# Initial states one by one instead of in groups of two, own scans from pair 13, two gated last states

### What is the reference?

```python
delta = softplus(dt_lr @ W_dt.T + dt_bias)          # 2048 x 512
dA    = exp(delta * A[n])                           # n: 16 states
dBu   = delta * Bp[n] * u
h[t]  = dA[t] * h[t-1] + dBu[t]                     # h[0] = 0, along the sequence
y     = sum over n of h * Cp[n]
y     = (y + D_skip * u) * silu(gate)
x     = layernorm(x + y @ W_out.T)
```

### What was edited?

The sums stay in groups of two states, but each state gets its own copy and its own products with one column of `place`: state n's initial value is made once pairs up to `state_to[n]` are summed, that is 7(n + 1) rounded up to an even number, so an even state no longer waits for the odd one behind it. Own scans come after pairs 13 + 7n and 15 + 7n, for states 0 to 14 (the last half of state 14 falls behind the loop). GpSimd's multiply and add take in state 13, and two gated states, 14 and 15, are left for the end. ScalarE makes a state's own decays one state earlier in its order, after the second half of the group's decays.

```diff
@@ -989,7 +989,7 @@
 
     bump = lambda n, s: ctx.enter_context(nc.sbuf_tensor(n, s, F32))
     keep["dskip"] = bump("out_dskip", [P, DB])
-    keep["Cg"] = [bump(f"C_gated{n}", [P, DB, CH]) for n in LAST[1:]]
+    keep["Cg"] = [bump(f"C_gated{n}", [P, DB, CH]) for n in LAST]
     for n, shape in (("w_out", [P, DB, D]), ("wq", [P, DK, D]), ("x_res", [P, LT, D]),
                      ("wq_first", [P, DK, HP, MAX0])):
         keep[n] = nc.alloc_sbuf_tensor_at("out_" + n, shape, F32, offset=AT[n])
@@ -997,7 +997,7 @@
 
 
 OUT_LOADS = 4
-LAST = (NS - 3, NS - 2, NS - 1)
+LAST = (NS - 2, NS - 1)
 
 
 def load_skip(nc, sp, io, keep):
@@ -1040,7 +1040,7 @@
         Bb = at("B_spread", [P, 2, GWIDE, CH], B_AT)
         Cb = at("C_spread", [P, 2, GWIDE, CH], C_AT)
         place = at("place", [P, GWIDE], PLACE_AT)
-        Cg = [at(f"C_gated{LAST[0]}", [P, DB, CH], OWN_BASE)] + keep["Cg"]
+        Cg = keep["Cg"]
         V1, wv = here("V1", [P, KT, H, 2 * HD]), here("wv", [P, DK, D])
         Kg = [here(f"Kg{g}", [ROWS, HG, S2], BF16) for g in range(G)]
         Qg = [here(f"Qg{g}", [ROWS, HG, CH], BF16) for g in range(G)]
@@ -1108,14 +1108,15 @@
         x1, wl = keep["x1"], keep["out_loaded"]
 
         BUNCH = COL_TILES // 2
-        OWN_LAG = 2
+        OWN_LAG = 1
         group_from = [PAIRS * g[0] for g in GROUPS]
         group_to = [PAIRS * (g[-1] + 1) for g in GROUPS]
+        state_to = [-(-PAIRS * (n + 1) // BUNCH) * BUNCH for n in range(NS)]
         tiled = keep["tiled"]
         TURN_AT, USE_AT = 4, 5
 
-        SCANS_AT = [19 + PAIRS * n for n in range(LAST[0])]
-        CUTS_OF = [((0, 2), (2, 4))] * LAST[0] + [((0, 2), (2, 4))] * len(LAST)
+        SCANS_AT = [13 + PAIRS * n for n in range(NS - 1)]
+        CUTS_OF = [((0, 2), (2, 4))] * NS
         SCANS_TO = [0]
         for n in range(NS):
             SCANS_TO.append(SCANS_TO[n] + len(CUTS_OF[n]))
@@ -1254,9 +1255,6 @@
                             [P, len(g), CH])).then_inc(ld[i % 2], 16)
                     if i == 0:
                         for i, n in enumerate(LAST):
-                            if i == 0:
-                                sp.wait_ge(s["y_done"], 1)
-                                sp.wait_ge(s["own_du"], 1)
                             sp.dma_start(Cg[i][:, DB - 1, :], scratch["bcd"][NS + n:NS + n + 1, :].broadcast_to(
                                 [P, CH])).then_inc(s["c_rows"], 16)
                 sp.wait_ge(s["tiled_done"], pairs_of(SPANS * NS - 3))
@@ -1301,11 +1299,11 @@
                         act.activation(dA[:, n % OB, d, 1:], ssm["delta"][:, d, :], ACT.Exp,
                                        scale=A[:, d, n:n + 1]).then_inc(s["step_done"], 1)
 
-                def group_out(g):
-
-                    act.wait_ge(s["summed"], group_to[g])
-                    if g:
-                        act.wait_ge(s["h0_in"], g)
+                def state_sums(n):
+
+                    act.wait_ge(s["summed"], state_to[n])
+                    if n:
+                        act.wait_ge(s["h0_in"], n)
                     act.copy(Hs[:], sum_ps[:]).then_inc(s["group_out"], 1)
 
                 def value_out(t):
@@ -1337,13 +1335,15 @@
                                 act.wait_ge(s["tiled_done"], pairs_of(q - EB))
                             act.activation(E[:, q % EB, d, :], S[:, d, p * SW:(p + 1) * SW], ACT.Exp,
                                            scale=A[:, d, n:n + 1]).then_inc(s["exp_done"], 1)
-                        if p == 0 and n >= OWN_LAG:
+                        if p == 0 and n >= 2 and n % GWIDE == 0:
+                            state_sums(n - 2)
+                        if p == 1 and n >= OWN_LAG:
                             own_step(n - OWN_LAG)
-                    for g in range(len(GROUPS)):
-                        if n == GROUPS[g][-1] + 1:
-                            group_out(g)
+                    if n >= 2 and n % GWIDE == 0:
+                        state_sums(n - 1)
                 for n in range(NS - OWN_LAG, NS):
                     own_step(n)
+                state_sums(NS - 2)
                 zero = keep["ident"][:, 0:1].unsqueeze(2).unsqueeze(3)
                 act.wait_ge(s["exp_done"], EXPS)
                 act.activation(V1[:, :, :, HD:], zero.broadcast_to([P, KT, H, HD]), ACT.Identity,
@@ -1351,7 +1351,7 @@
                 act.wait_ge(s["v1_set"], 1)
                 act.activation(V1[:, :, :, HD:HD + 1], zero.broadcast_to([P, KT, H, 1]), ACT.Identity, scale=0.0,
                                bias=1.0).then_inc(s["v1_set"], 1)
-                group_out(len(GROUPS) - 1)
+                state_sums(NS - 1)
                 act.activation(rt[:, 0:1], keep["ident"][:, 0:1], ACT.Sqrt)
 
                 act.wait_ge(s["row_set"], 1)
@@ -1466,7 +1466,6 @@
                     before(n + OB)
                 n = LAST[0] - 1
                 times_C(n)
-                before(n + OB)
                 pool.wait_ge(s["hc_done"], 2 * (n + 1))
                 pool.tensor_tensor(y[:], y[:], hC[:], ALU.add).then_inc(s["y_done"], 1)
                 pool.wait_ge(s["y_done"], n + 2)
@@ -1522,7 +1521,9 @@
                             pe.wait_ge(s["sum_zero"], 1)
                             pe.wait_ge(pre["bm_set"], 1)
                         elif p == group_from[g]:
-                            pe.wait_ge(s["group_out"], g)
+                            pe.wait_ge(s["group_out"], GWIDE * g)
+                        elif p in state_to[::GWIDE]:
+                            pe.wait_ge(s["group_out"], GWIDE * g + 1)
                         for j in range(2):
                             row = P // COL_TILES * ((2 * p + j) % COL_TILES)
                             mm = pe.matmul(sum_ps[row:row + GWIDE, :], Bm[:, 2 * (p % PAIRS) + j, p // PAIRS, :],
@@ -1530,16 +1531,16 @@
                                            stop=(p >= group_to[g] - BUNCH), skip_group_check=True)
                         mm.then_inc(s["summed"], 1)
 
-                def states_of(g):
-
-                    pe.wait_ge(s["group_out"], g + 1)
-                    if g:
-                        pe.wait_ge(s["h0_done"], GWIDE * g)
+                def state_of(n):
+
+                    pe.wait_ge(s["group_out"], n + 1)
+                    if n:
+                        pe.wait_ge(s["h0_done"], n)
                     else:
                         pe.wait_ge(s["place_loaded"], 16)
-                    lo, k = GROUPS[g][0], len(GROUPS[g])
+                    row = n % GWIDE
                     for d in range(DB):
-                        mm = pe.matmul(h0_ps[:, lo:lo + k, d], Hs[:, d * P:(d + 1) * P], place[:, 0:k], start=True,
+                        mm = pe.matmul(h0_ps[:, n:n + 1, d], Hs[:, d * P:(d + 1) * P], place[:, row:row + 1], start=True,
                                        stop=True)
                     mm.then_inc(s["h0_in"], 1)
 
@@ -1750,9 +1751,9 @@
                         tiled_pair(p)
                     if p > BUNCH and (p + 1) % BUNCH == 0:
                         sum_bunch(p - BUNCH - 1)
-                    for g in range(len(GROUPS)):
-                        if p == group_to[g] + TURN_AT:
-                            states_of(g)
+                    for n in range(NS):
+                        if p == state_to[n] + TURN_AT:
+                            state_of(n)
 
                 pe.wait_ge(s["mult_done"], ALL - 2)
                 pe.wait_ge(wl, 16 * OUT_LOADS)
@@ -1762,7 +1763,7 @@
                 sum_bunch(ALL - BUNCH)
                 pe.wait_ge(s["y_gated"], 1)
                 out_part(y, 0)
-                states_of(len(GROUPS) - 1)
+                state_of(NS - 1)
                 for k in range(1, DB):
                     out_part(y, k)
                 for i, n in enumerate(LAST):
@@ -1808,13 +1809,12 @@
                     dve.tensor_tensor(W[:, p % WB], tiled[p % TB][:], duT[:, 2 * i:2 * i + 2, :], ALU.mult).then_inc(
                         s["mult_done"], 1)
 
-                def state_out(g):
-                    lo, hi = GROUPS[g][0], GROUPS[g][-1] + 1
-                    dve.wait_ge(s["h0_in"], g + 1)
-                    for n in range(lo, hi):
-                        if n >= OB:
-                            dve.wait_ge(s["scan_done"], SCANS_TO[n - OB + 1])
-                        dve.tensor_copy(dBu[:, n % OB, :, 0], h0_ps[:, n, :]).then_inc(s["h0_done"], 1)
+                def state_out(n):
+
+                    dve.wait_ge(s["h0_in"], n + 1)
+                    if n >= OB:
+                        dve.wait_ge(s["scan_done"], SCANS_TO[n - OB + 1])
+                    dve.tensor_copy(dBu[:, n % OB, :, 0], h0_ps[:, n, :]).then_inc(s["h0_done"], 1)
 
                 def own_scan(n, i):
                     lo, hi = CUTS_OF[n][i]
@@ -1893,21 +1893,19 @@
                     if p == 0:
                         dve.wait_ge(pre["k_done"], pre["k_units"])
                         dve.memset(dA[:, :, :, 0:1], 0.0).then_inc(s["start_set"], 1)
```

(18 more changed lines are left out.)

### What does the profiler show before the change?

One profiled execution on the slowest core, in us unless ns is written; L12 is line 12 of the kernel. 1 busy time (PEld: TensorE's weight loads), 2 busy tenths in 40 slices (PEclk: granted clock), 3 DMA queues, 4 the chain that ended last, 5 costly groups with the idle time before them and its releaser, 6 DMA issues.

```text
span 422.9 us, 7286 instructions; the slowest of 8 cores (419.4 to 422.9 us)
## 1 busy us (share of the span) xinstructions
PE 392.5 (93%) x2748; PEld 244.8 (58%) x2748; DVE 354.0 (84%) x405; ACT 310.5 (73%) x469; POOL 158.9 (38%) x124
## 2 busy tenths in 40 slices
PE   4999979858899999999999999999999999999995
PEld 3555434536567666666666666668864555555574
DVE  1996998979788999999999999996579888887344
ACT  2467999968998979797979797840545777777543
POOL 0001070428787666666666666670120000000000
PEclk9999989997999999999999999999999999999999
DMA  6694020424650010101010000499138992000000
GB/s 175 176 274 130 1 92 0 109 41 69 66 112 4 1 51 2 50 2 51 2 42 11 28 23 2 142 154 152 31 84 135 129 225 50 2 2 3 2 0 28
DMA packets 23008, 28.03 MB, mean 66 GB/s; under 512 B 7938, under 2 KB 18531, under 8 KB 22564
## 3 DMA queue, kind: packets, MB, share of 16 engines
q1 hardware_dynamic: 21628, 26.57, 29.2%
q0 software_dynamic: 144, 0.82, 1.2%
q10 hardware_dynamic: 1200, 0.14, 0.2%
HBM read 23.41 MB, written 4.12 MB: 65 GB/s over the span
## 4 chain that ended last, share of the span: by engine, by line
PE 53%; DVE 18%; issue 14%; ACT 10%; DMA 3%; POOL 2%; DVEq 0%; SPq 0%; ACTq 0%; POOLq 0%
PE tiled_ps L1511 9%; DVE weighted L1808 8%; PE in_ps L325 7%; PE pv_ps L1652 6%; PE max_ps L1581 5%; PE exp_ps L1616 5%; PE sum_ps L1528 4%; PE out_ps L1549 3%; DVE h L1831 3%; PE v_ps L1562 2%; PE h_ps L1542 1%; DMA scratch_kd<-kpart 1%; DMA w_in<-in_WinT 1%; DVE half L1846 1%; ACT decay L573 1%
## 5 line engine op out<-in xcount | busy, mean ns | idle before, releaser
L1808 DVE TENSOR_TENSOR weighted<-tiled_ps,duT 128x1024 f32<-128x1024 f32 x112 | 130.1, 1210 | 8.7 <-PE tiled_ps L1511 8.2
L1511 PEld LDWEIGHTS tiled_ps<-ident,decay 128*128 128x128 f32 x888 | 96.4, 141 | 49.4 <-ACT decay L1338 32.0
L1338 ACT ACTIVATE decay<-S,A 128x896 f32<-128x896 f32 x120 | 114.5, 1038 | 0.0
L1511 PE MATMUL tiled_ps<-ident,decay 128*128 128x128 f32 x888 | 110.8, 276 | 2.0 <-ACT decay L580 1.1
L1384 ACT ACTIVATE PT<-exp_ps 128x512 f32<-128x512 f32 (+1 forms) x104 | 56.3, 596 | 24.9 <-PE exp_ps L1616 24.5
L1846 DVE TENSOR_REDUCE half<-max_ps 128x1 f32<-128x802 f32 x64 | 61.2, 988 | 9.3 <-PE max_ps L1581 8.9
L1528 PE MATMUL sum_ps<-weighted,Bm 128*2 128x512 f32 x448 | 58.3, 592 | 4.4 <-DVE weighted L1808 4.4
L1428 POOL TENSOR_TENSOR hC<-h,C_spread 128x512 f32<-128x512 f32 x26 | 30.9, 1188 | 50.2 <-DVE h L1831 50.2
L1831 DVE TENSOR_TENSOR_SCAN h<-dA,dBu 128x514 f32<-128x514 f32 x32 | 44.4, 1390 | 1.0
L1417 POOL TENSOR_TENSOR dBu<-du_own,B_spread 128x1024 f32<-128x1024 f32 x16 | 38.3, 2395 | 1.9 <-DMA B_spread<-scratch_bcd 1.9
L1616 PE MATMUL exp_ps<-Qg,Kg 102*128 102x256 bf16 (+1 forms) x208 | 33.6, 273 | 0.7 <-DVE Qg L1860 0.7
(11 more groups left out here) (205 smaller groups left out, 537.3 us busy)
## 6 DMA issues: line engine op xcount, KB each, us to landing
Kg<-scratch_kd SPq DMA_DIRECT2D x24, 200.1 KB
scratch_kd<-kpart SPq DMA_DIRECT2D x6, 384.0 KB, 7.5
B_spread<-scratch_bcd SPq DMA_DIRECT2D x8, 256.0 KB, 4.1
xT<-in_xT_before SPq DMA_DIRECT2D x4, 451.0 KB, 7.3
C_spread<-scratch_bcd SPq DMA_DIRECT2D x7, 256.0 KB, 3.7
mask_first<-in_mask SPq DMA_DIRECT2D x1, 1601.0 KB, 11.4
ctx<-in_ctxT SPq DMA_DIRECT2D x3, 512.0 KB, 8.2
pos_all<-in_kpos SPq DMA_DIRECT2D x1, 800.5 KB, 8.3
```

What stands on the lines that cost most here:

```text
L1338: act.activation(E[:, q % EB, d, :], S[:, d, p * SW:(p + 1) * SW], ACT.Exp, scale=A[:, d, n:n + 1]).then_inc(s["exp_done"], 1)
L1511: mm = pe.transpose(tiled[p % TB][:, j, d * P:(d + 1) * P], E[:, (SPANS * n + b * SPANS // NB) % EB, d, at:at + P], keep["ident"][:])
L1808: dve.tensor_tensor(W[:, p % WB], tiled[p % TB][:], duT[:, 2 * i:2 * i + 2, :], ALU.mult).then_inc(s["mult_done"], 1)
```

### How long did it take before?

| | |
|---|---|
| time, median of 3 runs | 426.27 us (425.89 to 427.31) |
| the profiled execution | 424.66 us, span 422.9 us |
| spans of the eight cores | 419.4 to 422.9 us |
| PE busy | 392.5 us (93%) |
| DVE busy | 354.0 us (84%) |
| ACT busy | 310.5 us (73%) |
| POOL busy | 158.9 us (38%) |
| L1808 DVE weighted, x112 | 130.1 us, 1210 ns each |
| L1831 DVE h scans, x32 | 44.4 us, 1390 ns each |
| L1309 ACT copies of the sums, x8 | 4.7 us, 586 ns each |

### Did it help?

The kernel now needs 0.62% more time.

The kernel after takes 428.91 us (median of 4 runs, 428.08 to 429.99) beside 426.08 us for the kernel before: a ratio of 1.0062, 95% interval 1.0032 to 1.0092. It is slower by 2.8 us. Every time given for a run is the median of its fast executions, as in some executions of a kernel the cores of one die show a lower granted clock and the kernel takes 8 us or more longer.

The account below looks back on a forecast made before the run. The prediction took TensorE and VectorE as almost equally full in the loop and TensorE alone as setting the end after it. It summed 1.4 + 2.8 - 3.5 = +0.7 us to 427.0 us, range 424.7 to 429.3 us.

Parts of the forecast that it names:

- forecast of no visible change: Whole kernel: 427.0 us, +0.7 us, no change that is easily seen; within 0.3% given a chance of 0.41.
- shorter tail: Behind the loop, where TensorE alone sets the end: one gated state of three leaves, about 3.5 us less.
- two more scans in the loop: VectorE ahead of the last weighing: two scans of about 1.3 us each, partly hidden by their earlier start, +1.4 us.
- second set of products in each period: TensorE in the loop: not all of it can be absorbed, 0.4 us in each of seven periods, +2.8 us.
- term for the loop: What the change adds in the loop: 1.4 us for VectorE's scans and 2.8 us for TensorE's extra sets.
- a few tenths to spare: ScalarE's copy of an even state must precede TensorE's next sums, with only this slack; no term in the sum.
- seven more sets in the loop: TensorE in the loop: seven more sets of eight small products, 0.79 us each, 5.5 us in all.
- state 12's multiply: The last multiply of state 12 moves to GpSimd's queue, which has time for it; no size given.
- The rival: Slower by over 0.3%, chance 0.36: extra sets in full and the copy's wait land on the loop, +3.4 us.
- The case of +3.4 us: The slower case in the loop and tail: 1.4 + 5.5 - 3.5 = +3.4 us, 429.7 us; slower given 0.36.

Follow-up runs that it names:

- both edits: Kernel after with the copy of state 0's sums made earlier and the odd states' products left out but for one: 428.75 us, ratio 1.0045.

### Why the range held and the forecast of no visible change did not

The prediction was 427.0 us, +0.7 us, as the sum of a shorter tail (-3.5 us), two more scans in the loop (+1.4 us) and the second set of products in each period (+2.8 us). It held a change within 0.3% for the likeliest. Measured were 428.91 us and +2.8 us: inside its range of 424.7 to 429.3 us, near the upper end, and with a ratio of 1.0032 to 1.0092 clear of 0.3%. The range held although the term for the loop was too small by 2.4 us; it was wide enough for that.

Below, the loop is the stretch from TensorE's first sum to the end of VectorE's last weighing, a period is the time for two states in it, a set is the eight small products of 0.79 us that make initial values, and 13 + 7n or 19 + 7n are the pairs behind which the own rows' scans stand.

**The tail was right.** One gated state less took it from 16.23 us to 12.80 us, -3.4 us, by the 16 products of that state on TensorE.

**The loop was mis-sized.** It grew by 6.6 us (167.8 to 174.4 us on all cores), not by 4.2 us. The runs split it:

- State-by-state initial values alone, with scans at 19 + 7n and the old tail, lengthened the loop by 1.3 us, to 169.1 us. Of eight more sets of 0.79 us, seven, the second of each period, fit into TensorE's waits: the period was 21.76 us, beside 21.84 us with one set, and in a stretch of 35 us TensorE was busy for 35.00 us, where it had been 33.51 us. What is left came at the start, with the set for state 0.
- The form with two gated states and the new order on ScalarE, still with scans at 19 + 7n, took 171.3 us, 2.2 us more. Most of that is a wait of 1.76 us on ScalarE's first copy. With that copy moved up alone, in the kernel after, the wait was gone and 1.15 us came back.
- Moving the scans to 13 + 7n took it to 174.4 us, 3.1 us more.

**The main cause is the place of the scans against the products.** With the scans at 13 + 7n the period of two states is 22.29 us; with them at 19 + 7n and everything else in the loop's order kept it is 21.76 us. Both values came out in two kernels each, with two or three gated states and either order on ScalarE. The rows of the traces show how. At 13 + 7n VectorE is behind from its scans and TensorE waits for it (0.46 us); TensorE's products then make VectorE wait (0.48 us); and only after that comes the next scan. At 19 + 7n a weighing and a scan stand ready on VectorE at one of the two sets, so that it waits 0.16 us there and 0.49 us at the other, and TensorE doesn't wait at all.

**The step that failed** is the pricing of the loop by amounts of work. The prediction charged 0.4 us per period to the second set of products, as the part that doesn't fit in TensorE's idle time. The number is near the 0.45 us by which the period grew, but that is luck, as the reason is not borne out: with the scans left alone the sets fit in fully. The products matter only beside the early scans: with three quarters of the odd states' products left out and the scans at 13 + 7n, the period fell to 21.83 us. Neither part costs 0.45 us per period by itself; the two together do. The prediction took the early scans for a relief, in a stretch that TensorE limits, and charged 1.4 us for two more of them; no run shows that term by itself.

**The wait on ScalarE's copy was seen, not priced.** The prediction named it with "a few tenths to spare" and put zero in the sum. In the steady state that held. In the first group TensorE stood 1.76 us before the copy was done, on all eight cores. The cause is ScalarE's new order, which the prediction didn't weigh: it puts 1.72 us of state 0's own decays ahead of the copy. With a copy for each state but the old order the same wait was 0.21 us.

**Two smaller readings were off.** The prediction counted seven more sets in the loop where there are eight (15 beside 7), and it named state 12's multiply as the one that moves to GpSimd where it is state 13's; neither changes its sum by more than the one set.

**The rival was closer, by luck.** The case of +3.4 us, 429.7 us, charged seven more sets at their full 0.79 us. The sets cost nearly nothing by themselves; it also named the copy's wait, but its sum has no term for it. Its loop came near (+6.9 us beside +6.6 us) because the sum of the real terms happens to be of that size.

### What carries over to other kernels?

When two engines are both over 95% busy (TensorE 33.51 and VectorE 34.38 of 35 us in the loop before) and feed each other through a few buffers, work that is added to one of them may cost nothing or more than half of its length (0 or 0.5 us per set of 0.79 us here), depending on what the other does at that moment: put it where the other engine is in long work of its own, and price a move of work by the period it gives, not by its amount. A new copy that must come before a producer may go on has to be checked at the start of the loop too, and so has every piece of work that is moved ahead of it on its own engine (1.72 us here). To judge such changes, compare stretches between two fixed events in the traces of all cores: here they repeat within 0.1 us, where whole runs differ by 1 us.

The Trainium skill, page "Perfetto Trace Analysis", section "Optimization Strategies", advises for a matmul engine that is idle waiting for others to speed up the engines that block it. The runs here agree that TensorE's waits were worth removing (3.1 us of loop between scans at 13 + 7n and at 19 + 7n), but VectorE did no less work for it; its scans only stood elsewhere.

### What did the runs show of the hardware?

Two gains in the loop, of 3.1 us with most of the odd states' products left out and 3.9 us with the first copy moved up as well, did not reach the end. Attention's first products wait for `negI`, a load of 32 KB that is issued last behind 1.2 MB of keys. It landed 15.9 us after its issue in the profiled core before and 17.7 us after, and with the odd states' products left out TensorE waited 1.4 to 3.7 us for it on seven of eight cores (two of eight before and after). It is issued 4 to 5 us behind the loop's end in the kernel after and in that one alike, so a shorter loop moves it too; why it then lands later is open.

Behind that wait the clock added its part. With the odd states' products left out, in the slowest core, TensorE waited 2.80 us and its granted clock was 0.50, the level of 1.2 GHz, for the next 6 us; four products of 128x256 took 1.91 us there and 1.03 us in a core of the kernel after at 1.00. Five cores with a clock of 0.50 to 0.56 in the first 3 us behind the wait took 121.6 to 123.1 us from attention's first product to the end of the kernel; the three cores at 1.00 took 119.9 to 120.1 us. In the kernel after it is the slowest core that paid: it waited 1.98 us, had a clock of 0.72 in the next 6 us and took 121.6 us. The length of the wait alone doesn't decide it: with both edits one core waited 2.74 us and kept 1.00.

TensorE's clock was granted in full through the loop, also where TensorE was never idle. After its wait of 8.06 us for y in the kernel after with the scans put back to 19 + 7n the granted clock fell to half (core 1; columns: time, PE, PEld, DVE, ACT, POOL, the granted clock, the DMA's share, GB/s):

```profile
272.00:280.00 8.00, 8.00 (x67) 5.18 (x60) 7.85 (x8) 5.66 (x7) 6.55 (x4) 1.00 0.97 200
280.00:289.00 9.00, 1.39 (x10) 0.12 (x9) 6.74 (x6) 2.07 (x3) 7.68 (x4) 0.82 0.85 123
289.00:294.00 5.00, 4.55 (x15) 4.01 (x16) 2.28 (x4) 0.00 (x0) 1.94 (x5) 0.50 1.02 131
```

0.50 is the level of 1.2 GHz. The last twelve of y's sixteen passes, 2.84 us in the kernel after, took 4.36 us here. The Trainium skill, page "TensorE: Matmul & The Clock Gate", section "Part 1: The HAM clock gate (the "warmup" mystery)", says that the throttled state is the default and that activity releases it; this trace agrees, with 1.00 in the full stretch and 0.50 behind the gap. So part of the tail's length in that run (23.5 us on this core, where 17 us were expected) is the clock and not the wait.
